# Bias semaphores, first keys by weight halves, later expert weights, and another loop boundary in a decoder layer

## The diff under test

- The two bias columns (bk, bq) keep `bias_loaded`; the two rows (bv, bo) get `rows_loaded`. ScalarE waits for the columns alone, VectorE and GpSimd for the rows.
- The first keys and queries are multiplied half by half: each half waits for its own half of the low weights. ScalarE splits both halves of the key weights ahead of x.
- SyncE loads the first half of the up weights and the latent weights in slot 2 of the cross attention in place of ahead of slot 0. ScalarE and GpSimd split that half in slot 3 in place of slot 1, and unroll four slots rather than two (SyncE three).
- TensorE's `attend(i, 0)` stands at the head of slot i + 1 and no longer at the end of slot i: the order of the instructions stays, the loop boundary now lies behind `project(i - 1)`.
- The one-column product for the output bias moves ahead of the first scores; the semaphore `cleared` is dropped.

```diff
     w_loaded = {n: [sem(f"w_loaded_{n}{h}") for h in range(2)] for n in "kqvo"}
 
     w_hi, w_lo, wo_lo = sem("w_hi"), sem("w_lo"), sem("wo_lo")
-    bias_loaded, bias_scaled = sem("bias_loaded"), sem("bias_scaled")
+    bias_loaded, rows_loaded, bias_scaled = sem("bias_loaded"), sem("rows_loaded"), sem("bias_scaled")
     zeros_ready, pow_ready, par_ready = sem("zeros_ready"), sem("pow_ready"), sem("par_ready")
     x_loaded, res_loaded = sem("x_loaded"), [sem(f"res_loaded{p}") for p in range(2)]
     res_biased = [sem(f"res_biased{p}") for p in range(2)]
...
         wait(sp, w_lo, 2)
         load_weight("v")
         load_weight("o")
-        sp.dma_start(bv_row[:], bv.partition_broadcast(P)).then_inc(bias_loaded, 16)
-        sp.dma_start(bo_row[:], bo.partition_broadcast(P)).then_inc(bias_loaded, 16)
+        sp.dma_start(bv_row[:], bv.partition_broadcast(P)).then_inc(rows_loaded, 16)
+        sp.dma_start(bo_row[:], bo.partition_broadcast(P)).then_inc(rows_loaded, 16)
         wait(sp, xln_ready, 4)
         sp.dma_start(xin[:], x_d[2]).then_inc(x_loaded, 16)
         for p in range(2):
...
 
         def bias_residual(m, p):
             wait(pool, res_loaded[p], 16 * m + 16)
-            wait(pool, bias_loaded, 64)
+            wait(pool, rows_loaded, 32)
             pool.tensor_tensor(xres[:, p, :], xres[:, p, :], bo_row[:], ALU.add).then_inc(res_biased[p], 1)
 
         def normalise(m, p, r):
...
             act.activation(oT[0][:], work.tile(f"O{p}")[:].rearrange("p (g t) -> p g t", g=4), ACT.Copy)\
                .then_inc(ohi_ready, 1)
 
-        split_weight("k", 0)
+        for h in range(2):
+            split_weight("k", h)
         for p in range(2):
             x_hi(0, p)
-        split_weight("k", 1)
         for h in range(2):
             split_weight("q", h)
-        act.wait_ge(bias_loaded, 64)
+        act.wait_ge(bias_loaded, 32)
         act.wait_ge(par_ready, 1)
         act.activation(bq_col[:], bq_col[:], ACT.Copy, scale=HD ** -0.5).then_inc(bias_scaled, 1)
         for e in range(2):
...
             split_low("v", h)
         for p in range(2):
             x_lo(1, p)
-        dve.wait_ge(bias_loaded, 64)
+        dve.wait_ge(rows_loaded, 32)
         dve.wait_ge(zeros_ready, 1)
 
         def softmax(m, p, done):
...
                 ins = pe.transpose(work.tile(u)[:, c * P:(c + 1) * P], xln[:, p, c * P:(c + 1) * P], ident[:])
             ins.then_inc(work.full_sem(u), 1)
 
-        def transposed(m, name, c):
+        def transposed(m, name, c, halves=None):
 
             u = f"{name}{c}"
             if u == "K0":
...
                     work.wait_read(pe, f"X{p}", m)
             work.wait_free(pe, u, m)
             w = w_hl[name.lower()]
-            split3(pe, work.tile(u)[:, 0:2 * P], lambda a, k: w[a][:, k, c * P:(c + 1) * P],
-                   lambda b, k: xT[m % 2][b][:, k, :], KC).then_inc(work.full_sem(u), 1)
+            half = KC // 2
+            for h in range(2):
+                if halves is not None:
+                    pe.wait_ge(w_lo, halves + h)
+                ins = split3(pe, work.tile(u)[:, 0:2 * P], lambda a, k: w[a][:, h * half + k, c * P:(c + 1) * P],
+                             lambda b, k: xT[m % 2][b][:, h * half + k, :], half, start=h == 0, stop=h == 1)
+            ins.then_inc(work.full_sem(u), 1)
 
         def values(m, p):
             u = f"V{p}"
...
         pe.wait_ge(const_step, 11)
         for p in range(2):
             x_transposes(0, p)
-        pe.wait_ge(w_lo, 2)
-        for c in range(4):
-            transposed(0, "K", c)
-        pe.wait_ge(w_lo, 4)
-        for c in range(4):
-            transposed(0, "Q", c)
+        for name, halves in (("K", 1), ("Q", 3)):
+            for c in range(4):
+                transposed(0, name, c, halves)
         for p in range(2):
             x_transposes(1, p)
 
...
 
     x_loaded, w_loaded, bias_loaded, c_loaded, cv_loaded = (
         sem(n) for n in ("x_loaded", "w_loaded", "bias_loaded", "c_loaded", "cv_loaded"))
-    const_step, cleared, band_ready, place_ready, pow_ready = (
-        sem(n) for n in ("const_step", "cleared", "band_ready", "place_ready", "pow_ready"))
+    const_step, band_ready, place_ready, pow_ready = (
+        sem(n) for n in ("const_step", "band_ready", "place_ready", "pow_ready"))
     pads_zeroed, ones_ready, outside_ready = sem("pads_zeroed"), sem("ones_ready"), sem("outside_ready")
     biases_ready, bo_ready = sem("biases_ready"), sem("bo_ready")
     res_loaded = sem("res_loaded")
...
                 load_x(i + 3)
             if real(i + 1):
                 load_value(i + 1)
+            if isinstance(i, int) and i == 2:
+                early.load_up(sp, 0)
+                early.load_latent(sp)
             if isinstance(i, int) and i == LAST - 2:
                 early.load_up(sp, 1)
 
         def rest():
             for stored in x_stored:
                 sp.wait_ge(stored, 16 * DUOS)
-            early.load_up(sp, 0)
-            early.load_latent(sp)
-            steps(sp, slot, LAST - 3, LAST, first_full=2)
+            steps(sp, slot, LAST - 3, LAST, first_full=3)
             early.load_rows(sp, y_stored)
             store(LAST - 1)
             store(LAST)
...
                 add_norm(i + 2)
             if real(i + 1):
                 spread_keys(i + 1)
-            if isinstance(i, int) and i in (1, LAST - 1, LAST):
-                for k in {1: (0, 1), LAST - 1: (2,), LAST: (3,)}[i]:
+            if isinstance(i, int) and i in (3, LAST - 1, LAST):
+                for k in {3: (0, 1), LAST - 1: (2,), LAST: (3,)}[i]:
                     early.up_low(pool, k)
 
         def rest():
-            steps(pool, slot, LAST - 2, LAST, first_full=2)
+            steps(pool, slot, LAST - 2, LAST, first_full=4)
             for c in range(KC):
                 early.lat_low(pool, c)
 
...
             for r in range(2, 4):
                 exp(i, 0, r)
             v_out(i, 0)
-            if isinstance(i, int) and i in (1, LAST - 1, LAST):
-                early.up_high(act, (1, LAST - 1, LAST).index(i) + (i > 1))
+            if isinstance(i, int) and i in (3, LAST - 1, LAST):
+                early.up_high(act, (3, LAST - 1, LAST).index(i) + (i > 3))
             if real(i - 1):
                 oT_out(i - 1)
             for r in range(4):
...
             v_out(i, 1)
             if real(i + 2):
                 apply_norm(i + 2)
-            if isinstance(i, int) and i == 1:
+            if isinstance(i, int) and i == 3:
                 early.up_high(act, 1)
 
         def rest():
-            steps(act, slot, LAST - 2, LAST, first_full=2)
+            steps(act, slot, LAST - 2, LAST, first_full=4)
             for r in range(4):
                 probT_out(LAST, 1, r)
             for c in range(LC):
...
 
         def softmax_of(m, p):
             max_of(m, p, 0)
+            if isinstance(m, int) and m == 0 and p == 0:
+                dve.tensor_tensor(bo_all[:], score[0][:, DIM - 1:DIM], bias["o"], ALU.add).then_inc(bo_ready, 1)
             for r in range(1, 4):
                 max_of(m, p, r)
                 less_max(m, p, r - 1)
...
             s = work.tile(u)[:, 0:2 * HPR * VC].rearrange("p (g c) -> p g c", c=VC)
             dve.reciprocal(rs[:], s[:, :, 2 * XHD:VC]).then_inc(rs_ready, 1)
             wait(dve, rs_ready, 2 * m + p + 1)
-            if isinstance(m, int) and m == 0 and p == 0:
-                dve.tensor_tensor(bo_all[:], work.tile(u)[:, DIM - 1:DIM], bias["o"], ALU.add).then_inc(bo_ready, 1)
             dve.tensor_tensor(o_rows[:, 2 * p:2 * p + 2, :].rearrange("p s (g e d) -> p (s g) e d", e=2, d=XHD),
                               s[:, :, 0:2 * XHD].rearrange("p g (e d) -> p g e d", d=XHD),
                               rs[:].unsqueeze(3).to_broadcast([P, 2 * HPR, 2, XHD]), ALU.mult)\
...
 
         def clear_pads():
             for b in range(2):
-                dve.memset(prob[b][:, :, :, KEYS:KROWS], 0.0).then_inc(cleared, 1)
+                dve.memset(prob[b][:, :, :, KEYS:KROWS], 0.0)
 
         def groups():
             dve.wait_ge(const_step, 5)
...
                 for r in range(4):
                     pe.wait_ge(attention.score_freed[r], 2 * DUOS)
                 pe.wait_ge(band_ready, 4)
+                pe.wait_ge(bias_loaded, 16)
+                pe.matmul(score[0][:, DIM - 1:DIM], w_two["o"], bias["v"], start=True, stop=True)
             pe.matmul(score[0][:, 0:2 * HQ * KEYS], ident_b[:],
                       band[:].unsqueeze(1).to_broadcast([P, 2 * HQ, KEYS]), start=True, stop=False)
             for r in range(1, 4):
...
             work.wait_free(pe, u, m)
             if isinstance(m, int) and m == 0 and u in AFTER:
                 wait_attention(pe, u)
-            if isinstance(m, int) and m == 0:
-                pe.wait_ge(cleared, 2)
             for g in range(4):
```

(6 more changed lines are left out.)

## The program it belongs to

```python
x = x + attn(layernorm(x))                    # causal, 32 heads of 16
x = x + xattn(layernorm(x), ctx_4096)         # 8 heads of 8, window of 16 keys, 64x64 weights
x = x + ffn(layernorm(x))

def attn(x):
    q, k, v = x @ Wq.T + bq, x @ Wk.T + bk, x @ Wv.T + bv
    return softmax(causal(q @ k.T / sqrt(16))) @ v @ Wo.T + bo     # per head

def ffn(h):                                   # ends in a layernorm with gamma and beta
    shared = (relu(h @ up_w) ** 2) @ down_w
    moe = (h @ fc1_w @ expert_w) * sum(top_k(h @ gate_w, 2))
    return layernorm(shared + moe @ fc2_w)
```

## Where the time went without the edit

| What | Value |
|---|---|
| time, median of 3 runs | 849.53 us (849.37 to 850.82) |
| the profiled execution: its time, its span | 854.11 us, 852.4 us |
| TensorE matmul busy | 786.8 us (92%) |
| VectorE, ScalarE, GpSimd busy | 511.4, 424.9, 317.6 us |
| granted TensorE clock over the span | 0.972 |
| granted clock in 24 to 28 us, 28 to 32 us | 0.50, 0.81 |
| key products (TensorE) start; second part of x split (VectorE) ends | 12.72 us; 11.2 us |
| ScalarE's wait ahead of scaling the bias columns, for the load of bo_row | 8.6 us, to 21.88 us |
| query products on TensorE | 25.5 to 33.7 us |
| first score products of the self attention | 35.3 us |
| expert stage: idle time of TensorE ahead of the 256 matmuls that begin with e_up_hi and c_xT_hi | 1.5 us, released by VectorE's c_xT_lo |

### One profiled run, no edit

How to read it: one execution, slowest core, us unless ns; L and a number is a source line. 1 busy time by engine, 2 the same in 40 slices (tenths; PEclk the granted TensorE clock), 3 DMA queues, 4 the chain that set the end, 5 groups by cost and what they waited for, 6 DMA issues and landing times. The chain is left out here.

```text
span 852.4 us, 32095 instructions
## 1 busy us (share of the span) xinstructions
PE 786.8 (92%) x13706; PEld 653.6 (77%) x13706; DVE 511.4 (60%) x1088; ACT 424.9 (50%) x841; POOL 317.6 (37%) x393
## 2 busy tenths in 40 slices
PE   4799999999999887999999999996999999999996
PEld 4788887888888565777777777773888998998894
DVE  5477777778886683666666666651563463453342
ACT  2645453554454345877777777863422321421320
POOL 2253233442333431522422422313443643552462
PEclk9899999999999898999999999999899999999999
DMA  7102102023101014123223223220501210220110
GB/s 273 48 2 76 52 26 74 3 77 111 52 27 38 27 55 160 63 80 105 62 84 101 62 81 104 87 87 17 198 29 47 74 51 23 74 74 0 50 50 25
DMA packets 31454, 58.07 MB, mean 68 GB/s; under 512 B 3872, under 2 KB 4128, under 8 KB 31392
## 3 DMA queue, kind: packets, MB, share of 16 engines
q1 hardware_dynamic: 31392, 57.18, 20.0%
HBM read 44.59 MB, written 12.58 MB: 67 GB/s over the span
## 5 line engine op out<-in xcount | busy, mean ns | idle before, releaser
L287 POOL TENSOR_TENSOR a_stage<-a_stage,a_rs 128x512 f32<-128x512 f32 x64 | 65.7, 1044 | 114.8 <-DVE a_rs L468 114.6
L997 DVE TENSOR_REDUCE b_mx<-bank 128x8 f32<-128x384 f32 x128 | 67.8, 550 | 34.7 <-PE bank L1127 34.7
L931 ACT ACTIVATE b_probT<-bank 128x512 f32<-128x512 f32 x128 | 66.9, 604 | 42.1 <-PE bank L1142 42.0
L1473 ACT ACTIVATE c_relu<-bank 128x256 f32<-128x256 f32 x64 | 24.3, 380 | 100.6 <-PE bank L119 100.6
L119 PE MATMUL bank<-c_xT_hi,e_up_hi 128*128 128x256 f32 x256 | 72.4, 283 | 1.5 <-DVE c_xT_lo L1528 1.5
L871 POOL TENSOR_TENSOR b_kmask<-b_k_flat,b_place_of 128x1024 f32<-128x1024 f32 x32 | 60.0, 1896 | 33.4 <-PE bank L1127 33.4
L119 PE MATMUL bank<-c_xT_lo,e_up_hi 128*128 128x256 f32 x256 | 72.2, 282 | 0.0
L119 PE MATMUL bank<-c_xT_hi,e_up_lo 128*128 128x256 f32 x256 | 72.1, 282 | 0.0
L1001 DVE TENSOR_TENSOR b_prob<-bank,b_mx 128x384 f32<-128x384 f32 x128 | 67.5, 548 | 0.0
L1142 PE MATMUL bank<-ident,b_prob 128*128 128x128 f32 x512 | 66.5, 286 | 0.1
L341 ACT ACTIVATE a_stage<-a_stage 128x512 f32<-128x512 f32 x64 | 40.1, 630 | 51.8 <-DVE a_stage L460 51.6
(11 more groups left out here) (201 smaller groups left out, 2162.8 us busy)
## 6 DMA issues: line engine op xcount, KB each, us to landing
a_xin<-in_x SPq DMA_DIRECT2D x8, 512.0 KB, 4.0
a_xres<-in_x SPq DMA_DIRECT2D x16, 256.0 KB, 3.4
after_attention<-a_yo SPq DMA_DIRECT2D x16, 256.0 KB, 2.1
b_xin<-after_attention SPq DMA_DIRECT2D x16, 256.0 KB, 2.7
b_xres<-after_attention SPq DMA_DIRECT2D x16, 256.0 KB, 3.3
b_cin<-in_ctx SPq DMA_DIRECT2D x16, 256.0 KB, 2.6
b_cin_v<-in_ctx SPq DMA_DIRECT2D x16, 256.0 KB, 2.8
after_window<-b_yo SPq DMA_DIRECT2D x16, 256.0 KB, 2.9
```

Source lines behind the costliest of these rows:

```text
L287: pool.tensor_tensor(prob[:, r], prob[:, r], rs[:, r].unsqueeze(2).to_broadcast([P, GH, SEQ]), ALU.mult).then_inc(prob_ready, 1)
L931: act.activation(probT[:, r], work.tile(u)[:].rearrange("p (g t) -> p g t", t=P), ACT.Copy)\
L997: dve.tensor_reduce(mx[:, r, :], scores_of(r), AX_X, ALU.max).then_inc(mx_ready, 1)
```

## Forecast, written ahead of the run

TensorE, busy for 92% of the span, was taken to bound all three places, its idle time being what can be won. 8 (start) + 8 (loop ends) + 5 (expert weights) = 21 us less: 828.5 us, range 820 to 836.

## Measured

Change in run time: -1.7%.

The changed kernel takes 835.51 us (median of 4 runs, 834.16 to 837.03) against 849.45 us for the kernel before (4 runs, 847.32 to 850.82): a ratio of 0.9827, 95% interval 0.98 to 0.9854, or 13.9 us less.

The account below looks back on a forecast made before the run.

Parts of the forecast that it names:

- 8 us at the start: First keys and queries: 5.4 us key output wait, 1.5 us weight halves, some 2 us clock, less about 1.
- 8 us at the loop's ends: Cross attention: TensorE stands 0.64 us at each of 14 loop ends, 8.9 us together; moving the boundary wins 8 us.
- 5 us by the later expert weights: Cross attention slot 1: if the 318 to 326 us load holds up instruction fetch, moving it wins up to 7, counted 5.
- Multiplying by weight halves: Start: first product begins when the second part of x is split, at 11.2 us rather than 12.7, saving 1.5 us.
- the expected wait of the third query product: Start: third query product waits on ScalarE's split of the value weights, about 1 us taken off the sum.
- cost nothing in slot 2: Cross attention slot 2: TensorE repeats code it has there, so no cost was counted for the moved weight load.
- behind `project` the branch should be covered: 8 us: Cross attention loop end: no such idle shows behind the expert loop's long 512-column matmuls, so 8 us are won.
- first passes to stall in slot 1: Cross attention slot 1: first passes may stall even without the weight load, so 5 us counted instead of up to 7.
- The opposite way that it named: 2.3 MB in slot 2 delay loads and ScalarE's code 8 us, clock costs 6, branch uncovered: about 851 us; slower 0.01.

## Afterwards

### Why the prediction was right and wrong

Predicted were 828.5 us (820 to 836), from 8 us at the start, 8 us at the loop's ends and 5 us by the later expert weights. Measured were 835.51 us, 13.9 us less and not 21. Right are the direction and, within their intervals, two of three terms; the middle one failed. The measured time lies half a microsecond below the upper end of the range: the width of the range holds it, not the sum.

**The main cause is the start.** ScalarE had waited for all four bias loads while it needed two, so TensorE stood 5.4 us for the keys' output and then made the queries at half clock. With the start's part alone put into the kernel before, the time fell from 850.16 to 841.73 us: 8.4 us (by the ratio's interval 6.7 to 14.9), with 8 predicted. In the changed kernel's trace the 5.4 us wait is absent, the clock is 1.00 through the query products, and the first store of duo 0 starts 7.9 us earlier. Inside the sum not every part came out. Multiplying by weight halves was to save 1.5 us and saved 0.9 (first key product at 11.78 us, 12.72 before), and the expected wait of the third query product measured 0.5 us, not 1. The first score products start 6.9 us earlier (28.42 us, 35.27 before), and about 1 us more is won in the rest of duo 0, for which the sum had no term. That the total meets the 8 so closely is in part luck.

**The expert weights were right in mechanism, and in size within the interval.** Predicted were 5 us, because the load holds up the fetch of the loop's code. With this part alone the time fell from 850.16 to 846.39 us, 3.8 us (by the ratio's interval 2.6 to 7.0). At the same instruction, after 44 small products of slot 1, TensorE stopped for 4.29 us with a DMA share of 1.07 and for 0.74 us with one of 0.22. The queue that carries instructions shows why: its packet starts at 325.22 us before, 3.1 us behind the beginning of `scores`, and at 320.84 us with the weights later, 0.2 us ahead of it; TensorE goes on 2.6 and 2.4 us behind the packet.

The prediction took the load to cost nothing in slot 2, since TensorE repeats code there. That held for the fetch only. In the changed kernel's trace ScalarE waits 2.3 us for the up weights in slot 3 and TensorE 1.29 us for ScalarE, and the way to the next scores takes 10.21 us instead of 8.65. With this part alone TensorE has no such wait.

**The step that failed is "behind `project` the branch should be covered: 8 us".** With the boundary alone the time was 850.09 against 850.16 us, a ratio of 1.0001 (0.9974 to 1.0028). With the boundary put back, the changed kernel took 839.51 us and not 835.51; those two times come from separate comparisons. In the comparison in which the kernel with the boundary put back took 839.51 us, one with the new boundary (and one load moved) took 837.32, 2.2 us less. So the boundary is worth 0 us alone and 2 to 4 us on top of the other parts; 8 us lie far outside the interval of the first (2.2 us less to 2.4 us more). Two things are missing from the sum:

- Not all of the 0.64 us belonged to the branch. Behind `project` the branch is covered, but 0.25 us stay ahead of `scores`, 3.7 us in all. They also stay when the boundary is moved behind `scores`, so they are not the branch's. The looped slots got shorter by 0.38 us (15.98 to 15.60), which over 13 turns is 4.9 us, and the slot behind the loop by 0.2: 5.1 us, not 8. The 14th of the stops before, 0.30 us behind the loop, was never as long as the others. What the 0.25 us are is not shown. `scores(i, 0)` waits on semaphores against register values in the loop, and in the unrolled last slot of the changed kernel the gap is absent; but the second `scores` of each turn has four such waits too and shows no gap, so if such waits are the reason, it lies in the two that the first one has beyond them, for the queries' read and the key mask.
- What the loop wins is lost where TensorE leaves it. With the boundary ahead of `attend`, TensorE stops in the first scores of slot 15 after 9 products for 1.85 us and works at a clock of 0.50 behind that: 11.03 us from scores to scores instead of 6.12. With the boundary alone it was 9.19 us, and with it put back 5.99. Counted to the end of the span, as another stop in the next scores is milder then, the loss is 3.5 us (299.7 against 296.2 us), 2.7 with the boundary alone, and about 3 against the kernel with the boundary put back. The gain of 5.1 us less these 3 leaves 2, near the 2.2 measured. For the boundary alone 4.9 less 2.7 leave 2.2 us, at the edge of what was measured; these are differences of single traces.

That this stop is a wait for code is read from the queue that carries instructions. The changed kernel's trace has no packet of it between 380 and 520 us, where the loop repeats, and these from 530 to 550 us (DMA queue: packets, MB):

```profile
q8 instruction: 4, 0.07, 1.2%
```

In the eight traces TensorE stops 55 times for more than 0.4 us with no releaser, the gaps ahead of the first scores of a slot aside, and each time one packet of this queue starts 2.2 to 2.9 us before TensorE goes on. From slot 3 on, the gaps between the turns of the loop have no packet. Five of the 55:

| Kernel, place (all in us) | packet starts | stop | TensorE goes on | behind the packet |
|---|---|---|---|---|
| before, slot 1 | 325.22 | 4.29 | 327.86 | 2.6 |
| later weights alone, slot 1 | 320.84 | 0.74 | 323.25 | 2.4 |
| changed, slot 15 | 533.22 | 1.85 | 535.72 | 2.5 |
| boundary alone, slot 15 | 549.19 | 1.22 | 551.59 | 2.4 |
| changed, with the load of rows later, slot 15 | 536.80 | 1.66 | 539.34 | 2.5 |

So a stop ends a nearly fixed time behind the start of a packet, and is long when the packet comes late. In slot 15 of the changed kernel the packet starts 1.5 us after `attend` began behind the loop (531.70 us), and the 128 products of `attend` and 22 instructions of `scores` are through 2.2 us after that beginning. From packet to going on it takes 2.5 us there, with a load of 512 KB of rows under way, and 2.5 us with that load moved later. That these packets are TensorE's own is inferred from the regular distance; the profile does not name their engine.

The whole trace has 47 packets of 0.77 MB, some 16 KB each. By the Trainium skill, "Runtime: NRT & Kernel Launch" (Instruction fetch mechanics), instructions are refilled in 16 KiB blocks and crossing into the next block is mostly hidden, as dispatch is slower. The size agrees; that it is hidden does not hold here, with stops of 0.7 to 4.4 us in `scores`, behind `attend`'s 128 short products.

The prediction expected first passes to stall in slot 1 and allowed for it there, but did not ask what the moved boundary does to the first pass behind the loop. The opposite way that it named (weights holding up slot 2, low clock, nothing covered, about 851 us) did not come about; of its steps only a wait of ScalarE for the weights occurred, at 1.6 us on TensorE's way.

Three parts alone sum to 8.4 + 3.8 + 0.1 = 12.3 us against 13.9 measured together, which the intervals do not tell apart. The 19.7 us between the two traces are no measure of the change: 5.4 of them arose in unrolled code that it hardly touches, where the kernel before and six kernels with other parts of the change all took 255.7 to 256.7 us.

### What to carry to other kernels

Give loads that are needed early a semaphore of their own: a count that also covers later loads makes the consumer wait for the last of them, and a paused TensorE pays a second time in clock. Keep bulk loads away from the moment at which an engine first runs into new code, above all into bursts of short matmuls. When a loop boundary is moved, count both ends: the gap saved in each turn, less the idle time that was never the branch's, and the first fetch behind the loop.

When bulk loads are moved, ask also which engine waits for what they bring. To tell a wait for code from other idle time without a releaser, look for a packet of the instruction queue some 2.5 us before the engine goes on.

### What the runs showed of the hardware

- The branch's cost depends on what follows and precedes it: nothing visible behind `project`'s two 512-column matmuls, 0.17 us behind `scores`, and about 0.4 us (0.64 less 0.25) behind `attend`.
- A stop of TensorE without a releaser, outside the gaps at the turns of the loop, ended 2.2 to 2.9 us after a packet of the instruction queue started, in all 55 cases over 0.4 us in eight traces. Its length depended on when the packet came: 4.29 us with 2.25 MB of weights under way, 0.74 us at the same instruction without them.
- Behind the stop of 1.85 us the clock stood at 0.50 for some 6 us (from about 535.5 to 542 us), so the stretch grew by 4.9 us in all. A stop of 0.74 us in the kernel with the later weights alone left the clock at 1.00. The length of the stop alone did not decide it: behind one of 1.07 us in slot 1 of the changed kernel the clock was 0.60 and 0.54 (320 to 324 us), behind one of 1.57 us in the kernel with the later weights alone 1.00.
- In fully unrolled code that was all but the same, one execution took about 5 us less than those of seven other kernels (251.16 us against 255.70 to 256.67).
